# Retention in chunks of 64 tokens with one mask product and three partial states

**Profile.** How to read it: one execution, slowest core, us unless ns; L and a number is a source line. 1 busy time by engine, 2 the same in 40 slices (tenths; PEclk the granted TensorE clock), 3 DMA queues, 4 the chain that set the end, 5 groups by cost and what they waited for, 6 DMA issues and landing times.

```text
span 300.8 us, 7136 instructions
## 1 busy us (share of the span) xinstructions
PE 245.7 (82%) x2725; PEld 169.4 (56%) x2725; DVE 203.9 (68%) x443; ACT 170.2 (57%) x245; POOL 149.7 (50%) x206
## 2 busy tenths in 40 slices
PE   7285658887998889799978899888999999768474
PEld 2163326545655566657656566665767667445363
DVE  6837994184377749778897678769865576666432
ACT  1027856777779568455547776678746742423121
POOL 4317563646665166654545565466535536160511
PEclk9759887999999999999999999999999999999958
DMA  5540000000000000000000000000000000000001
GB/s 174 144 128 1 2 0 1 3 2 0 2 2 0 2 2 1 2 2 1 20 2 0 22 0 2 20 2 0 21 0 5 0 2 20 0 0 3 0 20 35
DMA packets 7588, 4.85 MB, mean 16 GB/s; under 512 B 1522, under 2 KB 7300, under 8 KB 7556
## 3 DMA queue, kind: packets, MB, share of 16 engines
q1 hardware_dynamic: 6836, 4.08, 4.5%
q10 hardware_dynamic: 720, 0.33, 0.4%
HBM read 3.36 MB, written 1.05 MB: 15 GB/s over the span
## 4 chain that ended last, share of the span: by engine, by line
PE 38%; ACT 19%; issue 16%; DVE 16%; POOL 9%; DMA 1%; POOLq 0%; DVEq 0%; ACTq 0%
ACT P L481 10%; PE quad L1020 6%; DVE rot L700 5%; PE quad L1172 5%; ACT sc L450 4%; PE small L1101 3%; ACT PR L561 3%; PE quad L1005 3%; PE small L1104 3%; PE quad L1037 2%; DVE PR L817 2%; POOL P L362 2%; PE quad L996 2%; PE small L1062 2%; PE small L889 2%
## 5 line engine op out<-in xcount | busy, mean ns | idle before, releaser
L700 DVE TENSOR_REDUCE rot<-sc 128x4 f32<-128x1024 f32 (+1 forms) x48 | 56.6, 1206 | 8.7 <-POOL sc L328 8.7
L450 ACT ACTIVATE sc<-quad 128x1024 f32<-128x1024 f32 x48 | 46.6, 1022 | 16.8 <-PE quad L1005 9.7
L481 ACT ACTIVATE P<-quad 128x2048 f32<-128x2048 f32 x24 | 45.1, 1878 | 17.0 <-PE quad L1020 13.1
L328 POOL TENSOR_SCALAR_AFFINE_SELECT sc<-sc 128x512 f32<-128x512 f32 (+1 forms) x48 | 38.1, 805 | 17.3 <-ACT sc L450 17.3
L362 POOL TENSOR_SCALAR_AFFINE_SELECT P<-P 128x1024 f32<-128x1024 f32 (+1 forms) x24 | 33.5, 1398 | 24.6 <-ACT P L481 24.5
L617 DVE SCALAR_TENSOR_TENSOR f_z<-x,norm_f_mv,norm_f_rstd 128x128 f32<-128x128 f32 x32 | 16.1, 543 | 14.3 <-POOL norm_f_rstd L289 14.0
L381 POOL TENSOR_SCALAR_AFFINE_SELECT PR<-PR 128x2048 f32<-128x2048 f32 x8 | 16.5, 2066 | 18.2 <-ACT PR L561 18.2
L1005 PE MATMUL quad<-Kblk,Qp 32*128 32x512 f32 x128 | 19.0, 662 | 7.1 <-ACT sc L450 6.1
L1020 PE MATMUL quad<-Qm,Kblk 32*128 32x256 f32 x256 | 18.9, 410 | 7.0 <-ACT P L481 3.7
L817 DVE TENSOR_TENSOR PR<-quad,cret 128x2048 f32<-128x2048 f32 x8 | 18.3, 2290 | 6.8 <-PE quad L1172 6.7
L369 POOL TENSOR_TENSOR f_ka<-f_kr 128x256 f32<-128x256 f32 x16 | 9.9, 616 | 25.3 <-ACT f_kr L516 22.7
(11 more groups left out here) (124 smaller groups left out, 522.8 us busy)
## 6 DMA issues: line engine op xcount, KB each, us to landing
x<-in_x SPq DMA_DIRECT2D x8, 128.0 KB, 2.3
out<-x SPq DMA_DIRECT2D x8, 128.0 KB, 1.8
cret<-in_c_ret SPq DMA_DIRECT2D x1, 896.0 KB, 4.7
rope<-in_c_rope SPq DMA_DIRECT2D x1, 512.0 KB, 3.5
first<-in_c_first SPq DMA_DIRECT2D x1, 65.0 KB, 2.4
wa<-in_a_Wq ACTq DMA_DIRECT2D x1, 64.0 KB, 2.5
wa<-in_a_Wk ACTq DMA_DIRECT2D x1, 64.0 KB, 2.6
PR<-in_f_W_r ACTq DMA_DIRECT2D x1, 64.0 KB, 2.3
```

What stands on the lines that cost most here:

```text
L328: pool.affine_select(out=diagonal, in_=diagonal, compare_op=ALU.is_ge, fill=-BIG, base=0, pattern=[[0, 8 if k == 0 else 4], [-1, P]], chan ...
L450: act.activation(sc[:, n % 2, half, :], quad[:, half * 1024:(half + 1) * 1024], ACT.Copy).then_inc(scores_kept, 1)
L481: act.activation(dst, quad[:, :], ACT.Exp, scale=SCALE).then_inc(exp_done, 1)
L700: dve.tensor_reduce(dst, src, AX_X, ALU.max).then_inc(scores_max, 1)
```

**Old kernel.**

| of the profiled execution | |
|---|---|
| its own time, span of the trace | 302.87 us, 300.8 us |
| TensorE products (PE) | 245.7 us busy, 82% |
| VectorE (DVE) | 203.9 us, 68% |
| ScalarE (ACT) | 170.2 us, 57% |
| GpSimd (POOL) | 149.7 us, 50% |
| GpSimd mask of PR, line 381 | x8, 16.5 us |
| VectorE mask product, line 817 | x8, 18.3 us |
| chain that ended last | PE 38%, ACT 19%, issue 16%, DVE 16%, POOL 9% |
| PE busy, 80 to 240 us | 35.39 + 35.67 + 35.68 + 37.56 = 144.3 us |
| PE busy, 240 to 301 us | 17.91 + 16.09 + 10.80 = 44.8 us |

**Reference program.**

```python
Q = (x @ Wq + bq).reshape(B, S, H, DH).transpose(0, 2, 1, 3)   # K and V alike
scores = jnp.einsum('bhsd,bhtd->bhst', Q, K) / math.sqrt(DH)
mask = _decay_mask(S)                  # 0.99 ** (i - j) where i >= j, else 0
retained = jnp.einsum('bhst,bhtd->bhsd', scores * mask, V)
...
G = jax.nn.sigmoid(x @ Wg + bg)
return normed * G @ Wo + bo
```

**Patch.** Retention now works on four chunks of 64 tokens. R0 and R1 become one R0, whose 16 products put all diagonal blocks of a batch in the four-bank tile, even chunks on partitions 0 to 63 and odd ones on 64 to 127. One VectorE product masks them into a PR that now has two buffers; ScalarE's copy and GpSimd's mask are gone. The values are applied in 64 products of 64 rows and 64 columns in place of 32 of 128 and 128. Three states are formed (chunk 0, chunks 0 and 1 together, chunk 2) and applied. The feed-forward's gate product is written over `th` and not to a tile of its own. The bank table and the order of the stages on all four engines are new.

```diff
+CHUNK = 64
-        kdec = sb("kdec", [P, D])
-        state = sb("state", [P, D])
-        PR = sb("PR", [P, T, H, P])
+        kdec = sb("kdec", [P, T * D])
+        state = sb("state", [P, 3, D])
+        PR = sb("PR", [P, 2, H * P])
...
-            def rm1(i):
-                pool.wait_ge(ret_copied, i + 1)
-                weights = PR[:, 1, :, :]
-                pool.affine_select(out=weights, in_=weights, compare_op=ALU.is_ge, fill=0.0, base=0,
-                                   pattern=[[0, H], [1, P]], channel_multiplier=-1).then_inc(ret_masked, 1)
...
                 if i >= 2:
-                    act.wait_ge(F.gated, i - 1)
+                    act.wait_ge(F.x_ready, i - 1)
...
-                act.activation(kdec[:, :], psum("turn_k", i)[:, 0:D], ACT.Copy).then_inc(kdec_ready, 1)
-
-            def rc1(i):
-                act.wait_ge(ret_full, 2 * i + 2)
-                if i >= 1:
-                    act.wait_ge(oB_psum, i)
-                act.activation(PR[:, 1, :, :].rearrange("p h q -> p (h q)"), quad[:, :], ACT.Copy).then_inc(ret_copied, 1)
+                act.activation(kdec[:, :], psum("turn_k", i)[:, 0:T * D], ACT.Copy).then_inc(kdec_ready, 1)
...
-                if i >= 1:
-                    dve.wait_ge(F.x_ready, i)
                 free(i)
-                dve.scalar_tensor_tensor(out=F.u[:, :], in0=F.th[:, i % 2, :], scalar=1.0, in1=psum(F.name + "_v", i)[:, 0:S],
+                gate = F.th[:, i % 2, :]
+                dve.scalar_tensor_tensor(out=gate, in0=gate, scalar=1.0, in1=psum(F.name + "_v", i)[:, 0:S],
                                          op0=ALU.add, op1=ALU.mult).then_inc(F.gated, 1)
                 dve.wait_ge(F.gated, i + 1)
-                dve.tensor_tensor(flat(F.dst[:, i % 2, :, :]), F.u[:, :], flat(F.src[:, i % 2, :, :]), ALU.add).then_inc(F.x_ready, 1)
+                dve.tensor_tensor(flat(F.dst[:, i % 2, :, :]), gate, flat(F.src[:, i % 2, :, :]), ALU.add).then_inc(F.x_ready, 1)
...
-                dve.tensor_tensor(state[:, :], psum("b_kv", i)[:, 0:D], same_head, ALU.mult).then_inc(state_ready, 1)
+                dve.tensor_tensor(state[:, :, :], psum("b_kv", i)[:, 0:3 * D].rearrange("p (c d) -> p c d", c=3),
+                                  same_head.unsqueeze(1).to_broadcast([P, 3, D]), ALU.mult).then_inc(state_ready, 1)
...
-                dve.wait_ge(ret_full, 2 * i + 1)
-                if i >= 1:
-                    dve.wait_ge(oB_psum, i)
-                dve.tensor_tensor(PR[:, 0, :, :], quad[:, :].rearrange("p (h q) -> p h q", h=H),
-                                  past.unsqueeze(1).to_broadcast([P, H, P]), ALU.mult).then_inc(ret_kept, 1)
+                dve.wait_ge(ret_full, i + 1)
+                if i >= 2:
+                    dve.wait_ge(oB_psum, i - 1)
+                dve.tensor_tensor(PR[:, i % 2, :].rearrange("p (h q) -> p h q", q=CHUNK), quad[:, :].rearrange("p (h q) -> p h q", q=CHUNK),
+                                  past.unsqueeze(1).to_broadcast([P, 2 * H, CHUNK]), ALU.mult).then_inc(ret_kept, 1)
...
-                pe.transpose(psum("turn_k", i)[:, 0:D], qkS[:, i % 2, 1, 0:P], ident).then_inc(kB_psum, 1)
+                for t in range(T):
+                    ins = pe.transpose(psum("turn_k", i)[:, t * D:(t + 1) * D], qkS[:, i % 2, 1, t * P:(t + 1) * P], ident)
+                ins.then_inc(kB_psum, 1)
...
-                pe.matmul(psum("b_kv", i)[:, 0:D], kdec[:, :], quad_view(VB[:, i % 2, :, :, :])[:, 0:NCT, :, :], start=True, stop=True).then_inc(kv_psum, 1)
-
-            def retention(i, t):
+                values = quad_view(VB[:, i % 2, :, :, :])
+                pe.matmul(psum("b_kv", i)[:, D:2 * D], kdec[:, 0:D], values[:, 0:NCT, :, :], start=True, stop=True, skip_group_check=True)
+                for t in range(T):
+                    ins = pe.matmul(psum("b_kv", i)[:, 2 * t * D:(2 * t + 1) * D], kdec[0:CHUNK, t * D:(t + 1) * D], values[0:CHUNK, t * NCT:(t + 1) * NCT, :, :],
+                                    start=False, stop=True, skip_group_check=True)
+                ins.then_inc(kv_psum, 1)
+
+            def R0(i):
                 pe.wait_ge(qH_ready, i + 1)
-                bank_free(f"R{t}", i)
-                for g in range(NTILE):
-                    ins = pe.matmul(quad[:, g * 512:(g + 1) * 512].rearrange("p (n q) -> p n q", n=4), qkS[rows(g), i % 2, 1, t * P:(t + 1) * P],
-                                    qH[rows(g), i % 2, :, t * P:(t + 1) * P], start=True, stop=True)
+                bank_free("R0", i)
+                for t in range(T):
+                    for e in range(2):
+                        for g in range(NTILE):
+                            at = g * 512 + t * S
+                            ins = pe.matmul(quad[chunk(e), at:at + S].rearrange("p (n q) -> p n q", n=4), qkS[rows(g), i % 2, 1, chunk(2 * t + e)],
+                                            qH[rows(g), i % 2, :, chunk(2 * t + e)], start=(t == 0), stop=True, skip_group_check=True)
                 ins.then_inc(ret_full, 1)
...
+            def b_pv1(i):
                 pe.wait_ge(ret_kept, i + 1)
                 pe.wait_ge(vB_ready, i + 1)
-                bank_free("b_pv0", i)
-                retained(i, 0)
-
-            def b_pv1(i):
+                bank_free("b_pv1", i)
...
+                def own_chunks(e):
+                    for t in range(T):
+                        for n in range(4):
+                            for g in range(NCT):
+                                ins = pe.matmul(out[g * CT:(g + 1) * CT, chunk(2 * t + e)], VB[chunk(e), i % 2, t, 4 * g + n, :], weights[chunk(e), g, t, n, :],
+                                                start=(e == 0 and t == 0 and n == 0), stop=(e == 1 and n == 3), skip_group_check=True)
+                    return ins
+
+                own_chunks(0).then_inc(even_chunks, 1)
                 pe.wait_ge(state_ready, i + 1)
-                pe.matmul(psum("b_pv0", i)[:, P:S], state[:, :], qkS[:, i % 2, 0, P:S], start=False, stop=False, skip_group_check=True)
-                pe.wait_ge(ret_masked, i + 1)
-                retained(i, 1).then_inc(oB_psum, 1)
+                queries = qkS[:, i % 2, 0, :]
+                pe.matmul(out[:, P:S], state[:, 1, :], queries[:, P:S], start=False, stop=False, skip_group_check=True)
+                for n in range(2):
+                    pe.matmul(out[:, chunk(2 * n + 1)], state[:, 2 * n, :], queries[:, chunk(2 * n + 1)], start=False, stop=False, skip_group_check=True)
+                pe.wait_ge(even_chunks, i + 1)
+                own_chunks(1).then_inc(oB_psum, 1)
```

Of the new order, TensorE's last 16 stages, before and after:

```diff
-            b_turn_n(6); R1(7); b_kv(7); b_out(6); f2_v(5); b_pv0(7); b_pv1(7); b_turn_o(7)
-            b_turn_n(7); f2_turn(6); b_out(7); f2_rk(6); f2_turn(7); f2_rk(7); f2_v(6); f2_v(7)
+            b_kv(7); R0(7); b_pv1(6); b_turn_o(6); b_pv1(7); b_turn_o(7); b_turn_n(6); b_out(6)
+            b_turn_n(7); b_out(7); f2_turn(6); f2_rk(6); f2_turn(7); f2_rk(7); f2_v(6); f2_v(7)
```

More of the change, by code:

```diff
@@ L31 @@
 WARM = 18
+CHUNK = 64
 NSMALL = 4
 BANKS = {
[L36 to L45, removed]
[3 rows of a table removed]
[L49 to L57, removed]
[3 rows of a table removed]
+    "a_turn": (2, 1, 0, 2, 2, 0, 2, 2),
+    "a_qk": (2, 3, 2, 0, 0, 0, 0, 0),
+    "a_v": (3, 1, 3, 2, 3, 0, 3, 2),
+    "turnK": (2, 0, 1, 1, 1, 3, 1, 1),
+    "turnQ": (0, 1, 1, 1, 3, 2, 0, 0),
+    "turnQ2": (2, 1, 1, 3, 2, 3, 3, 3),
+    "pv0": (1, 3, 0, 2, 2, 0, 2, 1),
+    "o_turn": (3, 3, 1, 0, 2, 0, 3, 1),
+    "ctx_turn": (1, 2, 0, 1, 1, 0, 3, 0),
+    "a_out": (3, 0, 0, 1, 1, 0, 3, 0),
[3 rows of a table added]
+    "b_turn": (2, 0, 1, 0, 3, 1, 1, 0),
+    "b_qk": (2, 3, 1, 2, 3, 0, 2, 1),
+    "b_vg": (3, 3, 0, 2, 2, 1, 3, 3),
+    "turn_k": (2, 0, 3, 2, 3, 2, 2, 1),
+    "b_kv": (2, 2, 3, 2, 2, 2, 0, 1),
+    "b_pv1": (1, 0, 0, 1, 0, 2, 0, 0),
+    "b_turn_o": (2, 2, 1, 1, 0, 2, 3, 3),
+    "b_turn_n": (3, 2, 2, 2, 1, 3, 1, 3),
+    "b_out": (0, 1, 0, 0, 0, 3, 0, 2),
[3 rows of a table added]
 }
@@ L398, in _ @@
[L398 to L401, removed]
+            dev_a(0); dev_a(1); dev_a(2); rotate(0); dev_a(3); rotate(1); gmA0(0); gmB0(0)
+            dev_a(4); gmA1(0); gmB1(0); gmA2(0); gmB2(0); rotate(2); mask0(0); gmA0(1)
@@ new lines, in _ @@
+            gmB0(1); mask1(0); gmA1(1); gmB1(1); dev_a(5); mask2(0); gmA2(1); dev_a(6)
+            gmB2(1); gmA0(2); gmB0(2); rotate(3); gmA1(2); gmB1(2); dev_f1(0); gmA2(2)
+            gmB2(2); f1_sq(0); mask0(1); mask1(1); mask2(1); dev_b(0); mask0(2); rotate(4)
+            mask1(2); mask2(2); gmA0(3); gmB0(3); gmA1(3); dev_f1(1); gmB1(3); dev_r(0)
+            gmA2(3); dev_f1(2); f1_sq(1); gmB2(3); gmA0(4); rotate(5); gmB0(4); dev_f2(0)
+            f1_sq(2); dev_b(1); dev_a(7); gmA1(4); mask0(3); gmB1(4); mask1(3); dev_b(2)
@@ new lines, in _ @@
+            mask2(3); f2_sq(0); gmA2(4); gmB2(4); gmA0(5); rotate(6); gmB0(5); dev_f1(3)
+            dev_r(1); mask0(4); dev_r(2); mask1(4); f1_sq(3); dev_f2(1); mask2(4); dev_b(3)
```

(93 more changed lines are left out.)

134 lines of the change are left out of this document (22 added, 112 removed), and 12 rows, old and new, of the table BANKS.

**Effect.** The edit saved 2.7% of the run time.

| | kernel before | changed kernel |
|---|---|---|
| median | 303.95 us (10 runs) | 296.19 us (11 runs) |
| ratio | | 0.9734, 95% interval 0.9688 to 0.9781 |
| profiled execution, span | 302.87 us, 300.8 us | 296.67 us, 295.0 us |
| TensorE busy, idle (span less busy) | 245.7, 55.1 us | 251.1, 43.9 us |
| ScalarE, GpSimd busy | 170.2, 149.7 us | 156.3, 133.7 us |

The change is faster by 2.7%. Ratios compare fast executions alone (one more than 1.5% above the fastest of its kernel is left out), so 0.9734 is not the ratio of the two medians, and where most executions of a kernel are that slow, its fastest is given beside the median. In this pair of profiles the span falls by 5.8 us: TensorE is busy 5.4 us longer and idle 11.2 us less.

The account below looks back on a forecast made before the run. TensorE, busy 144.3 of 160 us from 80 to 240 us, and the four-bank tile serving eight stages in turn were taken to bound it. +13 work, -9 waits, -10 end make -6: 305 - 6 = 299 us, range 289 to 311.

Parts of the forecast that it names:

- One use of the four-bank tile fewer, -9 us by waits that go: Between 80 and 240 us, dropping the second retention block frees the four-bank tile 3 us a batch; waits on it fall 9 us.
- -10 us at the end, from 3.2 us of latency for each of three late batches: Late in the kernel the second block's products, copy and mask lie on the chain; three batches save 3.2 us each, 10 us.
- +13 us for added TensorE work: Value records, state products and second key turn add 15 to 20 us on TensorE, some 13 where it is nearly full.
- The score products keep their 18.2 us: Retention's score products on TensorE keep their column count, and so their 18.2 us of busy time.
- The way to the slower side: 34 ns a record (+9) and the end's gain lost (+6): Short value records keep 34 ns (+9); the last two batches wait on each other (+6): 314 us; slower by over 2%: 0.25.
- The gate product in place: Writing the feed-forward's gate product in place was said to change no duration.

**Why the prediction was right in sum and wrong in its terms.**

The main cause of the gain is that the second score block is gone with its ScalarE copy and GpSimd mask. Left out of the kernel before, with the second half's values taken with the first block's weights, it took the time from 302.7 to 294.1 us (0.9705, 0.9671 to 0.974); the change measured 0.9734. Leaving out copy and mask alone gave 297.3 us against 303.0, leaving out the block's products alone nothing (303.3 us). The chunks keep that gain because their extra TensorE work costs nothing in sum in the new stage orders: a kernel with one block of 128 in place of two, and without chunks, took 295.8 us in the new orders and banks, the changed kernel 296.2 us. The orders bring no gain of their own, but the chunks need them: in the old orders, with the second block's stages struck out, they took 316.5 us in the fastest of four executions and 324.1 us in the median.

- **One use of the four-bank tile fewer, -9 us by waits that go.** This term had no working behind it, only the 16 us of idle time as a bound. A gain is there, but not shown to come by this way. With only copy and mask left out, the kernel before got 5.7 us faster and TensorE's idle time fell from 55.1 to 49.8 us, yet its waits for that tile to be emptied only from 22.7 to 21.7 us. Between the profiles before and after they fell to 10.4 us; with the block left out they were 20.3 us in the old orders and 14.4 us in the new ones, so about half of that fall goes with the new orders, which gained nothing by themselves.
- **-10 us at the end, from 3.2 us of latency for each of three late batches.** Mis-sized. The chain that ended last does hold the second block's copy three times late in the kernel before, but the mask behind it in pieces of 0.41, 1.21 and 0.29 us, and the sum took the longest for all three. From the last attention residual to the end of the span the kernel took 51.9 us before and 50.5 us after: 1.4 us. With the second block left out in the old orders this stretch was 292.2 - 244.2 = 48.0 us, 3.9 us shorter than before, and 4.7 us came ahead of it, so even there the end gave less than half of 10 us. Part of the difference between 3.9 and 1.4 us goes with the clock: near the end it was half from about 277 to 287 us in the changed kernel, from about 285 to 292 us in the kernel before and from about 279 to 283 us with the block left out.
- **+13 us for added TensorE work.** This is the step that failed. I counted 15 to 20 us: value records at 26 ns, +9 us; state products and key turn, +10 us; the score products unchanged. The profile has 17.7 ns a value record (18.1 us for 1,024), +0.8 us in all; +11.4 us for state products and key turn; and the score products at 9.0 us, not 18.2. So +3.0 us in the retention and +5.4 us over the kernel. The +10 us came out nearly right, but not from its own working: 80 more records at the 0.23 us I named make 18 us, and the discount for fewer columns was a guess. The second half of the error is larger: I took a nearly full TensorE (144 of 160 us) to pass its extra work on to the time. In sum it did not, though the engine then worked 154 of the same 160 us. 7.3 us more work cost 0.4 us in the new orders, and in the old ones 9 us less work gave nothing that was measured while copy and mask stayed. It is not that nothing was passed on: the last batch left attention 2.9 us later than in the kernel with one block and no chunks, and all but 0.6 us of that was made good behind it.
- **The score products keep their 18.2 us.** They did not: 16 products of 64 weight columns a batch took half the time of 8 of 128, 9.0 us for 18.2 us over the kernel, for the same number of columns. The Trainium skill, TensorEngine Tiling (Array Packing), section Tiling Modes, lists 32 rows by 64 columns as eight tiles where 32 by 128 has four. The halved time fits that, but the cause is not shown: with the loop turned so that the halves no longer alternate the products took 9.2 us, as good as the same.
- **The way to the slower side: 34 ns a record (+9) and the end's gain lost (+6).** The first did not come, the second mostly did. It missed the larger danger, the clock. With the chunks in the old orders the profiled execution was 22.1 us longer than before in its span, at a clock of 0.894 on average: 34.2 us of the span were not granted, against 12.9 us before. The fastest execution had 0.924. The new orders are given less of the clock too, 0.935 against 0.957.
- **The gate product in place.** Not tried by itself, nor was PR's second buffer. Its two groups on VectorE went from 417 to 409 and from 546 to 493 ns.

So two errors of opposite sign met: a price of 13 us that was not there, and gains put at 19 us where 8 were measured. The sum, -6 us, was close to the measured 303.95 - 296.19 = 7.8 us for that reason, and that was luck.

**What to carry to other kernels.**

Where one buffer is filled by TensorE and emptied by others in turn, ask of each use what its emptying costs, and not only what its products cost: leaving out 1.9 us copies and their masks gained 5.7 us, and leaving out 9 us of products beside them gained nothing. Busy shares don't say which is which: the run with both left out had nearly all its saving in TensorE's busy time, and only runs with one of them at a time told the cause. Nor do the waits that a trace puts down to the buffer: they fell by 12.3 us with the change, and by 1.0 us in the run that shows most of the gain. Change the form of a stage and the order around it together: the same chunks took 316.5 us at best in the old orders, with stages only struck out of them, and 296 us in new ones.

**What the runs showed of the hardware.**

- The granted clock took much of what a bad order cost. One more copy of 1.86 us a batch in the changed kernel cost 30 us in the fastest execution and 42 us in the median, and in the profile 34 us more of the span were not granted (52.9 against 19.2 us). Where the falls were looked at, TensorE had been idle: busy 0.01 of 2 us from 160 to 162 us in the chunks with old orders, 0.05 of 2 us from 192 us in the kernel with the copy; then 1.2 GHz for some microseconds. Not every partly idle stretch was followed by a fall: in the kernel before TensorE was busy 0.98 of 2 us from 256 us, and the clock stayed at 2.4 GHz. The Trainium skill, TensorE: Matmul & The Clock Gate, section HAM oscillation, tells of such a case with waits for DMA: an engine that waits between bursts is throttled again and pays for each restart. The trace agrees, here with waits for other engines.
- Short value products were cheaper than their form suggests: 64 records of 64 rows and 64 columns in 1.03 us, 16 ns each with four column tiles in use, against 1.01 us for 32 records of 128 and 128, 32 ns each. Rows and columns were halved together, so the runs don't say which of them halved the time. The Trainium skill, TensorE: Matmul & The Clock Gate, section Back-to-back issue gap, has a floor of some 25 ns between the starts of short products; here, over different tiles, the mean is below it, and the measurement decides.
- Executions of two of the kernels differed more than the others did: 316.5 to 324.7 us for the chunks in the old orders (clock 0.924 to 0.894) and 326.1 to 341.6 us for the kernel with the copy (0.882 to 0.829), each with a lower clock in its longer ones. A low clock by itself does not bring this: two blocks in the new orders took 345.3 to 346.3 us at 0.874 to 0.879, and with long value products the chunks in the old orders took 311.9 to 313.8 us. Why is open.
